# Three fp32r matmuls per product against one fp32 matmul in a four-layer graph network

## The edit

`product` issues one matmul of the first members of its two pairs. Every tensor declared fp32r becomes fp32, so that the "high" parts, still written by a plain copy, are the unsplit values; low parts are still computed (they come out as zero) and still waited for. Gather and scatter issue one matmul instead of two. Places that multiply the parts without `product` (`first_square`, `vectors`) keep their matmuls, now in fp32, and `keep_busy` keeps its count, with fp32 operands.

```diff
-F32R = mybir.dt.float32r
 def product(pe, out, lhs, rhs, start=True, stop=True):
-    pe.matmul(out, lhs[0], rhs[0], start=start, stop=False)
-    pe.matmul(out, lhs[0], rhs[1], start=False, stop=False)
-    return pe.matmul(out, lhs[1], rhs[0], start=False, stop=stop)
+    return pe.matmul(out, lhs[0], rhs[0], start=start, stop=stop)
...
-        Lh = sb("Lh", [P, C, N], F32R)
-        Ll = sb("Ll", [P, C, N], F32R)
+        Lh = sb("Lh", [P, C, N], F32)
+        Ll = sb("Ll", [P, C, N], F32)
...
-        U = sb("U", [P, C, W], F32R)
+        U = sb("U", [P, C, W], F32)
...
-    sh.GZ = room("GZ", [P, C, 2, NE], F32R)
+    sh.GZ = room("GZ", [P, C, 2, NE], F32)
...
-    sh.GsT = room("GsT", [P, NE // P, N], F32R)
+    sh.GsT = room("GsT", [P, NE // P, N], F32)
...
                 for c in range(C):
                     cols = slice(c * D, (c + 1) * D)
-                    for part in (XH, XL):
-                        ins = pe.matmul(act_bank(("G", n)), part[:, n % 2, cols], GZ[:, c, :, :],
-                                        start=(c == 0 and part is XH), stop=(c == C - 1 and part is XL))
+                    ins = pe.matmul(act_bank(("G", n)), XH[:, n % 2, cols], GZ[:, c, :, :],
+                                    start=(c == 0), stop=(c == C - 1))
...
                 for k in range(K):
-                    for part in (vah, val):
-                        ins = pe.matmul(act_bank(("S", n)), part[:, n % QB, k, :], GsT[:, k, :],
-                                        start=(k == 0 and part is vah), stop=(k == K - 1 and part is val))
+                    ins = pe.matmul(act_bank(("S", n)), vah[:, n % QB, k, :], GsT[:, k, :],
+                                    start=(k == 0), stop=(k == K - 1))
```

More of the change, by code:

```diff
@@ L603, in take_over @@
     masks = at[0]
-    sh.GZ = room("GZ", [P, C, 2, NE], F32R)
+    sh.GZ = room("GZ", [P, C, 2, NE], F32)
     weights = at[0]
-    sh.GsT = room("GsT", [P, NE // P, N], F32R)
+    sh.GsT = room("GsT", [P, NE // P, N], F32)
     sh.aWT = room("aWT", [P, 3, P])
     sh.kept = at[0]
-    sh.WT = (room("WTh", [P, J, P], F32R), room("WTl", [P, J, P], F32R))
+    sh.WT = (room("WTh", [P, J, P], F32), room("WTl", [P, J, P], F32))
     sh.W2T = room("W2T", [P, J, P])
@@ L616, in take_over @@
     for part in "hl":
-        bn["AhT" + part] = room("AhT" + part, [P, C, N], F32R)
-        bn["XZ" + part] = room("XZ" + part, [P, 2, C, D], F32R)
+        bn["AhT" + part] = room("AhT" + part, [P, C, N], F32)
+        bn["XZ" + part] = room("XZ" + part, [P, 2, C, D], F32)
         bn["turned" + part] = room("turned" + part, [P, N], offset=at[0] - 4 * N)
@@ L621, in take_over @@
     for part in "hl":
-        bn["GH" + part] = room("GH" + part, [P, 2, N], F32R)
+        bn["GH" + part] = room("GH" + part, [P, 2, N], F32)
     bn["iota"] = room("iota", [P, N], I32)
@@ L644, in phase_main @@
         sb, sem = allocators(nc, ctx)
-        AT = (sb("ATh", [P, C, N], F32R), sb("ATl", [P, C, N], F32R))
+        AT = (sb("ATh", [P, C, N], F32), sb("ATl", [P, C, N], F32))
         Wg0 = sb("Wg0", [P, D])
-        Wg1h = sb("Wg1h", [P, D], F32R)
-        Wg1l = sb("Wg1l", [P, D], F32R)
+        Wg1h = sb("Wg1h", [P, D], F32)
+        Wg1l = sb("Wg1l", [P, D], F32)
         RB0 = sb("RB0", [P, C, D])
         RB1 = sb("RB1", [P, N])
-        XSh = sb("XSh", [P, 2, C, D], F32R)
-        XSl = sb("XSl", [P, 2, C, D], F32R)
+        XSh = sb("XSh", [P, 2, C, D], F32)
+        XSl = sb("XSl", [P, 2, C, D], F32)
         here = nc.sbuf_base
-        yh = sb("yh", [P, BABY, N], F32R)
+        yh = sb("yh", [P, BABY, N], F32)
         mixes0 = nc.alloc_sbuf_tensor_at("mixes0", [P, BABY, N], F32, offset=here)
-        yl = sb("yl", [P, BABY, N], F32R)
-        B2h = sb("B2h", [P, C, 2, D], F32R)
-        B2l = sb("B2l", [P, C, 2, D], F32R)
+        yl = sb("yl", [P, BABY, N], F32)
+        B2h = sb("B2h", [P, C, 2, D], F32)
+        B2l = sb("B2l", [P, C, 2, D], F32)
         B1 = sb("B1", [P, C, 2, D])
         later = nc.sbuf_base
-        LS = sb("LS", [P, 8, N], F32R)
-        WI = sb("WI", [P, 2, 2, 4, D], F32R)
-        WH = sb("WH", [P, 2, 4, D], F32R)
+        LS = sb("LS", [P, 8, N], F32)
+        WI = sb("WI", [P, 2, 2, 4, D], F32)
+        WH = sb("WH", [P, 2, 4, D], F32)
         H1 = sb("Hodd", [P, QB, N])
@@ L2019, in phase_attention @@
         V = UV[:, :, NE:2 * NE].rearrange("p n (k d) -> p n k d", k=K)
-        XH = sb("aXH", [P, 2, N], F32R)
-        XL = sb("aXL", [P, 2, N], F32R)
+        XH = sb("aXH", [P, 2, N], F32)
+        XL = sb("aXL", [P, 2, N], F32)
         assert nc.sbuf_base <= sh.consts_at
@@ L2033, in phase_attention @@
         va = sb("va", [P, QB, K, D])
-        vah = sb("vah", [P, QB, K, D], F32R)
-        val = sb("val", [P, QB, K, D], F32R)
+        vah = sb("vah", [P, QB, K, D], F32)
+        val = sb("val", [P, QB, K, D], F32)
         norms = [(sb(f"n{k}work", [P, 3, NB * C]), sb(f"n{k}scale", [P, NB * C]), sb(f"n{k}shift", [P, NB * C]))
@@ L2560, in diffusion_gnn_stack @@
             sh.bias0 = esb("bias0", [P, sh.C, sh.D])
-            sh.LT = [(esb(f"LT{r}h", [P, sh.C, sh.N], F32R), esb(f"LT{r}l", [P, sh.C, sh.N], F32R))
+            sh.LT = [(esb(f"LT{r}h", [P, sh.C, sh.N], F32), esb(f"LT{r}l", [P, sh.C, sh.N], F32))
                      for r in range(BABY)]
-            sh.E = (esb("Eh", [P, BABY, NCO // BABY, sh.D], F32R), esb("El", [P, BABY, NCO // BABY, sh.D], F32R))
+            sh.E = (esb("Eh", [P, BABY, NCO // BABY, sh.D], F32), esb("El", [P, BABY, NCO // BABY, sh.D], F32))
             phase_operators(nc, sh, d)
```

## The computation

```python
x = _layernorm(x + L0(x, adj))  # eight Euler steps: h += dt * (alpha*0.5*(adj@h - h) + h@w_eff - h + x0)
x = _layernorm(x + L1(x, adj))  # relu(adj@(x@Wg0+bg0)), relu(adj@(h@Wg1+bg1)), then four LSTMs over windows of 1..4 nodes
x = _layernorm(x + L2(x, adj))  # A_hat@x, @W1.T, batch norm, relu, @W2.T, batch norm
x = _layernorm(x + L3(x, adj))  # attention over 256 edges: gather, scores, softmax by source, scatter, @W_out.T
```

## Baseline

| | before |
|---|---|
| time, median of 3 runs | 995.52 us (994.5 to 995.93) |
| the profiled execution: span | 994.9 us |
| TensorE busy | 933.1 us, 94%, 5202 matmul records |
| TensorE weight loads | 801.6 us, 81% |
| VectorE / ScalarE / GpSimd busy | 664.6 / 546.2 / 311.3 us |
| granted TensorE clock, mean | 0.95 to 1.00 in every stretch |
| TensorE busy in 0 to 95 us | 87.45 us |
| in 95 to 830 us | 708.31 us (sum of the stretches) |
| in 830 to 995 us | 137.36 us |

### Its profile

The page is one execution under the profiler, slowest core; times in us unless marked ns, Lnnn a source line. Parts: engine busy times, 40 slices in busy tenths (PEclk is TensorE's granted clock), DMA queues, the critical chain, the costliest instruction groups (busy, mean ns, idle before and its releaser), DMA issues. The chain is left out here.

```text
span 994.9 us, 14572 instructions
## 1 busy us (share of the span) xinstructions
PE 933.1 (94%) x5202; PEld 801.6 (81%) x5202; DVE 664.6 (67%) x1628; ACT 546.2 (55%) x1136; POOL 311.3 (31%) x289
## 2 busy tenths in 40 slices
PE   7999998999999999999999999899989999978993
PEld 5689987899998898998889899788778974556773
DVE  7665444445647657665755775598887877788867
ACT  2042314764636565554656564557677648475667
POOL 3011222331233234223323333224333230155663
PEclk9999999999999999999999999999999999999998
DMA  8040011001010100101010010301010000000014
GB/s 227 2 82 22 2 43 64 22 22 43 1 44 1 43 22 1 43 2 43 1 43 22 3 42 1 125 1 56 14 39 22 1 1 1 0 1 1 1 43 127
DMA packets 33994, 31.62 MB, mean 32 GB/s; under 512 B 8450, under 2 KB 28034, under 8 KB 33924
## 3 DMA queue, kind: packets, MB, share of 16 engines
q1 hardware_dynamic: 32900, 30.64, 10.0%
q10 hardware_dynamic: 960, 0.07, 0.1%
q0 software_dynamic: 64, 0.00, 0.0%
HBM read 22.83 MB, written 7.87 MB: 31 GB/s over the span
## 5 line engine op out<-in xcount | busy, mean ns | idle before, releaser
L1368 ACT ACTIVATE gates<-psum,gbias 128x256 f32<-128x256 f32 (+2 forms) x312 | 159.2, 565 | 70.5 <-PE psum L67 66.1
L65 PE MATMUL psum<-LS,WI 128*128 128x256 f32 (+2 forms) x312 | 104.1, 334 | 8.8 <-ACT gates L1368 6.2
L78 POOL TENSOR_TENSOR LS<-A,LS 128x512 fp32r<-128x512 f32 (+2 forms) x44 | 48.6, 1105 | 177.5 <-ACT LS L1353 177.4
L67 PE MATMUL psum<-LS,WI 128*128 128x256 f32 (+2 forms) x312 | 102.9, 330 | 0.0
L66 PE MATMUL psum<-LS,WI 128*128 128x256 f32 (+2 forms) x312 | 102.9, 330 | 0.0
L78 POOL TENSOR_TENSOR LS<-Hodd,LS 128x512 fp32r<-128x512 f32 (+2 forms) x44 | 48.3, 1097 | 153.2 <-ACT LS L1353 153.2
L78 DVE TENSOR_TENSOR yl<-psum,yh 128x512 fp32r<-128x512 f32 x58 | 39.6, 689 | 65.5 <-ACT yh L1310 43.9
L78 POOL TENSOR_TENSOR XSl<-X,XSh 128x512 fp32r<-128x512 f32 x32 | 43.0, 1344 | 107.0 <-ACT XSh L1305 107.0
L65 PE MATMUL psum<-B2h,LT2h 128*128 128x256 f32 x256 | 72.7, 284 | 1.0 <-DVE X L1481 1.0
L65 PEld LDWEIGHTS psum<-LS,WI 128*128 128x128 f32 x312 | 59.2, 190 | 17.4 <-POOL LS L78 10.2
L67 PE MATMUL psum<-B2h,LT2l 128*128 128x256 f32 x256 | 72.4, 283 | 0.0
(11 more groups left out here) (379 smaller groups left out, 2699.8 us busy)
## 6 DMA issues: line engine op xcount, KB each, us to landing
WI<-lstm_weights SPq DMA_DIRECT2D x14, 512.0 KB, 3.6
WH<-lstm_weights SPq DMA_DIRECT2D x11, 512.0 KB, 4.6
X<-in_x SPq DMA_DIRECT2D x16, 256.0 KB
out<-X SPq DMA_DIRECT2D x16, 256.0 KB, 2.3
lstm_weights<-WI SPq DMA_DIRECT2D x4, 512.0 KB, 3.2
lstm_weights<-WH SPq DMA_DIRECT2D x3, 512.0 KB, 2.7
A<-in_adj SPq DMA_DIRECT2D x4, 256.0 KB, 4.4
z_A<-in_adj SPq DMA_DIRECT2D x1, 1024.0 KB, 5.3
```

What stands on the lines that cost most here:

```text
L65: pe.matmul(out, lhs[0], rhs[0], start=start, stop=False)
L67: return pe.matmul(out, lhs[1], rhs[0], start=False, stop=stop)
L78: return eng.tensor_tensor(out, full, high.bitcast(F32), ALU.subtract)
L1368: act.activation(gates[:, gate, 0:n], sh.psum[:, gate, 0:n], ACT.Tanh if gate == G else ACT.Sigmoid, bias=gbias[:, p_ - 1, gate:gate + 1]) ...
```

## Timing with the edit

The kernel now needs 21.9% more time.

The kernel went from 995.72 us to 1212.62 us (medians of four runs each): a ratio of 1.2187, 95% interval 1.2155 to 1.2218, or +217 us. The prediction was 1223 us, range 1195 to 1248.

A forecast was written before the change was run, and what follows sets the result against it. The prediction took TensorE, busy 933.1 of 994.9 us, as the bound. Its terms summed to +253 us of TensorE time, less 25 us absorbed by idle time: about 995 + 228 = 1223 us, between 1195 and 1248.

The forecast's parts named there:

- Two records are one fp32 matmul: Plain fp32 matmuls: two passes, 0.86 us at 512 columns; rival, one pass of 0.43 us, near 800 us (faster: chance 0.02).
- The products: Products, three fp32r matmuls each, become one fp32 matmul: 94 + 33 + 23 + 16, together 166 us more TensorE time.
- the term for 512 columns: Products of 512 columns: 536 x 0.176 = 94 us more TensorE time, each going from 0.68 to 0.86 us.
- Gathers and scatters: Gathers go from 0.46 to 0.86 us, 64 times, +26 us; scatters the same, 32 times, +13 us.
- Matmuls that lose no partner: 32 vector and 44 keep-busy matmuls only change type: +0.63 us each, +20 and +28 us of TensorE time.
- What idle time absorbs: TensorE idles 28 us in the last 165 us and 27 us in the main phase; 25 us taken off the added work.
- Low parts still made: The low parts still being made cost nothing new; no engine but TensorE gets more work.

## Looking back

### Why the prediction was right

The main cause of the slowdown: an fp32 matmul occupies TensorE for as long as four streams of its columns, an fp32r matmul for one. Three fp32r matmuls of 512 columns took 0.68 us from start to start and the one fp32 matmul that replaced them takes 0.86 us; at 256 columns 0.36 became 0.43. Since TensorE was busy 94% of the span before, nearly all of the added work became time: TensorE's busy time grew by 245 us (933.1 to 1177.9) and the kernel by 217 us (995.7 to 1212.6).

**Two records are one fp32 matmul.** The trace before had fp32 matmuls with records 0.43 us apart. Read as one record per matmul, fp32 would have cost less than three fp32r matmuls and the kernel would have become faster. The loop in the code issues 32 of these matmuls and the trace held 64 records, so the prediction took 0.86 us each. After the change 64 gathers left 128 records. The price of four streams was tested by itself: with four fp32r matmuls per product in place of three the kernel took 1203.2 us, with only the products turned into fp32 it took 1138.4 us. The Trainium skill says the same on the page "FP8 and Floating Point Precision", section "TensorE Precision Notes": true fp32 takes four passes through the array. The trace agrees in the price, 0.858 us for 512 columns where four streams at 2.4 GHz are 0.853 us; it shows them as two records. The prediction put it as two passes at half speed, which comes to the same time and which no run here tells apart.

**The products.** Predicted were 166 us of TensorE work; with the products alone changed TensorE was busy 156.5 us longer and the kernel took 143 us more. The step was right, its size 6% too large. Nearly all of the excess is in the term for 512 columns, predicted at 94 us. Counted in the trace from each record's start to the next start (or to its own end before a gap), the products of 512 columns went from 377.4 to 460.1 us, +83 us, while those of 256, 384 and 340 columns grew by 33, 23 and 15 us, as predicted (33, 23, 16). The prediction priced an fp32r matmul of 512 columns at the densest spacing, 0.228 us; the 1596 of them before took 0.236 us on average. 75 of them were followed only after 0.30 us or more at the full clock, short delays that count as busy time, and 21 ran in stretches at the lower clock level. The count of 536 products was four too high, which is 0.7 us.

**The clock.** In the two profiled executions the mean granted clock rose from 0.983 to 0.994. What was withheld of the full clock is (1 - 0.983) x 994.9 = 17 us before and (1 - 0.994) x 1210.2 = 7 us after, so an estimate of what the changed kernel gains by it is at most 10 us. It is likely much less: executions of the kernel before with a clock of 0.987 or 0.988 were only 1 to 2 us shorter than those with 0.982 or 0.983.

**Gathers and scatters.** Predicted 26 + 13 = 39 us of work; changed alone they gave 35.5 us of TensorE time (968.6 against 933.1) and 24.5 us of kernel time, all in the last phase, where 11.5 us of idle time took the rest. Before, these records too followed each other less densely than the prediction took them, 0.25 us for a gather's instead of 0.23.

**Matmuls that lose no partner.** Here a matmul simply becomes four times as dear. The prediction had 32 vector products and 44 keep-busy matmuls, 48 us; it overlooked the 12 matmuls of the first matrix square, written out without the helper `product` and so not halved but turned to fp32 as they stood (+0.63 us each, 8 us; the trace gives +5.6 us, for most of them ran at the lower clock level before). Changed alone this group made the kernel 52 us slower: 28 in the operators, 24 through the keep-busy matmuls. A quarter of the slowdown comes from 88 matmuls in which no group of three is exchanged for one. A filler matmul is free only while it fits into idle time; and the dearer fillers did not raise the clock: with this group alone in fp32 the granted clock of the last phase was 0.92, against 0.94 before.

**What idle time absorbs.** Predicted 25 us; TensorE's idle time fell from 61.8 to 32.3 us, by 29.5 us. So the miss of 10 us is made of 8 us less added work (245 instead of 253 us) and 4.5 us more absorbed, together 12.5 us, less the 2 us by which the medians (217 us) lie further apart than the two profiled spans (215.3 us). The 8 us less work is partly luck: the overlooked first square made the sum too small, the dense spacing of 512 columns made it too large by more.

**Low parts still made.** They were said to cost nothing new. With nearly all of them taken out of the changed kernel, VectorE lost 122 us of work and GpSimd 167 us, and the kernel took 1206.8 instead of 1212.6 us: 6 us, inside the 32 us that TensorE idles.

With the first square the counted work is 261 us, and 245 us were measured. Of the difference of 16 us, 11 us are in the products (154.6 us more in the changed kernel against 166) and 5 us in the other matmuls (90.2 us more against 95). How much of the 11 us is the clock and how much the short delays before, and what ended each of these delays, is not settled; no run separates them.

### What to carry to other kernels

Price a matmul by its moving columns times the streams of its type, and read that price from start to start of consecutive records, after dividing the records by the matmuls that the code issues. One fp32 matmul replaces four fp32r matmuls of the same shape at about break-even, so against three it loses, against two (a gather with an exact 0/1 operand) it loses more, and where a single matmul only changes type it costs four times as much. When TensorE is busy 94% of the span, freeing other engines buys almost nothing, and a change of type has to be followed to every tile that shares it, fillers too.

### What the runs showed of the hardware

An fp32r matmul carries a larger fixed part than an fp32 record. In dense stretches at a granted clock of 1.00 fp32r matmuls started 0.2275, 0.1735, 0.155 and 0.12 us apart at 512, 384, 340 and 256 columns. The line through the first and the last has 0.42 ns per column, one column per cycle of 2.4 GHz, and some 13 ns that don't depend on the columns; the two others lie on it. The records of fp32 matmuls lay 0.429, 0.3225, 0.286 and 0.216 us apart: twice the time per column, 0.83 ns, and 2 to 3 ns fixed. That is why four fp32r matmuls are dearer than one fp32 matmul, by about 0.05 us, which over the 1348 products is 67 us; the kernel with four fp32r matmuls per product was 65 us slower than the one with one fp32 matmul. On the page "TensorE: Matmul & The Clock Gate", section "Back-to-back issue gap", the Trainium skill gives N/2.4 + 2.5 ns for an isolated matmul, 216 ns at 512 columns, and 131 ns for a sustained stream. The fp32 records have the 2.5 ns, once per record of two streams; the fp32r matmuls took 12 ns more than the formula, and nothing here comes near 131 ns.

The granted clock was mostly higher where TensorE was busier, but not always. In the last phase before the change its mean was 0.94 with TensorE busy 81% of the phase; in the changed kernel it was 0.98 with 91%; with one fp32r matmul per product the main phase had 0.78 with 66%. Yet with only the matmuls without a partner in fp32 the last phase had 0.92 with 85%. At the lower level (1.2 GHz) fp32r matmuls of 512 columns start 0.43 us apart, as in the operators of the kernel before:

```profile
15.13 0.63 PE L442 MATMUL psum<-LT0l,Lh 128*128 128x512 f32 x1
15.56 0.63 PE L440 MATMUL psum<-LT0h,Ll 128*128 128x512 f32 x1
15.98 0.63 PE L442 MATMUL psum<-LT0l,Lh 128*128 128x512 f32 x1
...
16.93 0.39 PE L440 MATMUL psum<-LT0h,Ll 128*128 128x512 f32 x1
17.16 0.40 PE L442 MATMUL psum<-LT0l,Lh 128*128 128x512 f32 x1
```

A start-to-start time of 0.43 us at 512 columns can thus mean two things, an fp32r matmul at the lower level or half an fp32 matmul at the upper one; the granted clock and the duration (0.63 against 0.59 us) tell them apart. In the changed kernel the same stage ran in fp32 at the upper level.
